# The last sequence's down blocks in full floats, with its two token halves finished apart

## The diff under test

The last sequence (`SEQ - 1`) no longer splits its blocks 0 to 3. Its six down blocks are float products with `down_unit`, which now holds all six scaled weight blocks; ScalarE scales the four new ones once (`scale_last_downs`), after the main loop and ahead of the drain. Their second square and their low part fall away. The sums of token tiles 0 and 1 go to `bank_y` and those of tiles 2 and 3 to `bank_a`; the last down block signals after each half. VectorE finishes each half by itself in `y_sb`, `stats[0]`, `mean_var[0]`, and GpSimd in `var_eps[0]` and `rstd[0]` (the buffers of the first layer norm), so `z_sb` and its statistics aren't used for the last sequence. VectorE normalises both halves, and the store of half 0 is issued ahead of that of half 1.

```diff
         down_parts = sb("down_parts", [P, 2, NS, E], F16)
-        down_unit = sb("down_unit", [P, max(NB - NS, 1), E])
+        down_unit = sb("down_unit", [P, NB, E])
         largest, largest_one = sb("largest", [P, 3]), sb("largest_one", [P, 1])
...
         floor2, over2 = sb("floor2", [P, 3]), sb("over2", [P, 3])
...
         bank_o, bank_y = pb("bank_o"), pb("bank_y")
+        half_bank = (bank_y, bank_a)
         bank_h = [pb("bank_h0"), pb("bank_h1")]
...
+        def is_split(q, b):
+
+            return b in SPLIT and not is_one_of(q, SEQ - 1)
+
         def after_r2_read(eng, q, b):
-            if b % NB in SPLIT:
+            if b % NB in SPLIT and not (b >= 0 and is_one_of(q, SEQ - 1)):
                 after(eng, r2_lo, NS, q.k, SPLIT.index(b % NB) + 1 + b // NB * NS)
...
                 after(eng, down_done, NB, q.k, b + 1)
...
                     load(s[k + 2])
+            store_half(s[SEQ - 1], 0)
             store_half(s[SEQ - 1], 1)
-            store_half(s[SEQ - 1], 0)
             sp.wait_ge(stored[0], 16 * (SEQ // 2 + 1))
...
                 pool.tensor_tensor(z_shift[:], neg_mean[:], rstd[1][:], ALU.mult).then_inc(z_scale, 1)
+
+            def z_rstd_half(q, h):
+                tiles = slice(2 * h, 2 * h + 2)
+                after(pool, z_stats, 1, q.k, h + 1)
+                if h == 0:
+                    after(pool, x1_set, 1, q.k, 1)
+                pool.tensor_tensor(var_eps[0][:, tiles], mean_var[0][:, tiles, 1], eps_ln[:, tiles], ALU.add).then_inc(z_scale, 1)
+                after(pool, z_scale, 4, q.k, 2 * h + 1)
+                pool.tensor_tensor(rstd[0][:, tiles], var_eps[0][:, tiles], minus_half[:, tiles], ALU.pow).then_inc(z_scale, 1)
...
             root_of_weight(s[SEQ - 1])
-            low_part(s[SEQ - 1], 0)
-            low_part(s[SEQ - 1], 1)
-            low_part(s[SEQ - 1], 2)
-            low_part(s[SEQ - 1], 3)
             z_rstd(s[SEQ - 2])
-            z_rstd(s[SEQ - 1])
+            z_rstd_half(s[SEQ - 1], 0)
+            z_rstd_half(s[SEQ - 1], 1)
...
         def _(act):
...
                 last.then_inc(parts_hi, 1)
-                for i, b in enumerate(WHOLE):
-                    act.mul(down_unit[:, i], down_sb[:, b], over2[:, 2:3]).then_inc(parts_hi, 1)
+                for b in WHOLE:
+                    act.mul(down_unit[:, b], down_sb[:, b], over2[:, 2:3]).then_inc(parts_hi, 1)
+
+            def scale_last_downs():
+
+                for b in SPLIT:
+                    last = act.mul(down_unit[:, b], down_sb[:, b], over2[:, 2:3])
+                last.then_inc(units_set, 1)
...
                 after(act, w_made, 1, q.k, 1)
...
                 after_r2_read(act, q, b - 3)
-                if b in SPLIT:
+                if is_split(q, b):
                     i = SPLIT.index(b)
...
                     after(act, down_done, NB, q.k, SPLIT[i - NSLOT] + 1 + (i - NSLOT) // NS * NB)
...
+            scale_last_downs()
             square(s[SEQ - 3], 4)
...
             square(s[SEQ - 3], 5)
...
-            def normalise_second_half(q):
-
-                after(dve, z_scale, 4, q.k, 2)
-                after(dve, z_set, 1, q.k, 0)
-                after(dve, stored[q.par], 16, q.half, 16)
-                for t in range(2, NT):
-                    last = dve.tensor_scalar(z_out[q.par][:, t, :], z_sb[:, t, :], mean_var[1][:, t, 0:1], rstd[1][:, t:t + 1],
+            def finish_half(q, h):
+
+                after(dve, down_done, NB, q.k, NB + h)
+                tokens_of = slice(2 * h * E, 2 * (h + 1) * E)
+                dve.scalar_tensor_tensor(out=y_sb[:].rearrange("p t e -> p (t e)")[:, tokens_of], in0=half_bank[h][:, tokens_of],
+                                         scalar=ffn_unit[:, 0:1], in1=x1[q.ring][:].rearrange("p t e -> p (t e)")[:, tokens_of],
+                                         op0=ALU.mult, op1=ALU.add).then_inc(z_sum, 1)
+                after(dve, z_sum, 1, q.k, h + 1)
+                for t in (2 * h, 2 * h + 1):
+                    last = dve.bn_stats(stats[0][:, t, :], y_sb[:, t, :])
+                last.then_inc(z_bn, 1)
+                after_alone(dve, z_bn, 1, q.k, h + 1)
+                for t in (2 * h, 2 * h + 1):
+                    last = dve.bn_aggr(mean_var[0][:, t, :], stats[0][:, t, :])
+                last.then_inc(z_stats, 1)
+
+            def normalise_half(q, h):
+
+                after(dve, z_scale, 4, q.k, 2 * h + 2)
+                if h == 0:
+                    after(dve, stored[q.par], 16, q.half, 16)
+                for t in (2 * h, 2 * h + 1):
+                    last = dve.tensor_scalar(z_out[q.par][:, t, :], y_sb[:, t, :], mean_var[0][:, t, 0:1], rstd[0][:, t:t + 1],
                                              ALU.subtract, ALU.mult)
-                last.then_inc(z_set, 1)
+                last.then_inc(z_half_set, 1)
...
                 route_link(C, 6)
...
             gated(s[SEQ - 1], 5)
-            add_experts(s[SEQ - 1])
-            z_sums(s[SEQ - 1])
-            z_statistics(s[SEQ - 1])
-            normalise_second_half(s[SEQ - 1])
+            finish_half(s[SEQ - 1], 0)
+            finish_half(s[SEQ - 1], 1)
+            normalise_half(s[SEQ - 1], 0)
+            normalise_half(s[SEQ - 1], 1)
...
         def _(pe):
...
                     after(pe, z_sum, 1, q.k, 0)
-                if b in SPLIT:
+                if b == 0 and is_one_of(q, SEQ - 1):
+                    pe.wait_ge(units_set, 1)
+                if is_split(q, b):
                     i = SPLIT.index(b)
...
                     for t in range(NT):
...
                     after(pe, r2_set, NB, q.k, b + 1)
+                    if b == 0 and is_one_of(q, SEQ - 1):
+                        after(pe, v_kept, 2, q.k, 1)
                     for t in range(NT):
-                        last = pe.matmul(bank_y[:, t * E:(t + 1) * E], r2[b % 3][:, t * P:(t + 1) * P],
-                                         down_unit[:, WHOLE.index(b)], start=(b == 0 and t == 0), stop=(b == NB - 1),
+                        bank = half_bank[t // 2] if is_one_of(q, SEQ - 1) else bank_y
+                        last = pe.matmul(bank[:, t * E:(t + 1) * E], r2[b % 3][:, t * P:(t + 1) * P], down_unit[:, b],
+                                         start=(b == 0 and (t == 0 or t == 2 and is_one_of(q, SEQ - 1))), stop=(b == NB - 1),
                                          skip_group_check=True)
+                        if b == NB - 1 and t == 1 and is_one_of(q, SEQ - 1):
+                            last.then_inc(down_done, 1)
                 last.then_inc(down_done, 1)
...
             def step(A, B, C, D):
```

More of the change, by code:

```diff
@@ L154, in layer_program @@
         stored = [sem(f"stored{i}") for i in range(2)]
-        parts_set, parts_hi, largest_set = sem("parts_set"), sem("parts_hi"), sem("largest_set")
+        parts_set, parts_hi, largest_set, units_set = sem("parts_set"), sem("parts_hi"), sem("largest_set"), sem("units_set")
         largest_turned, largest_spread = sem("largest_turned"), sem("largest_spread")
@@ L254, in store_half @@
             def store_half(q, h):
-                after(sp, (z_half_set, z_set)[h], 1, 0 if h == 0 else q.k, 1)
+                after(sp, z_half_set, 1, h, 1)
                 sp.dma_start(tokens(out, q.k)[:, 2 * h:2 * h + 2], z_out[q.par][:, 2 * h:2 * h + 2]).then_inc(stored[q.par], 16)
@@ L485, in normalise_z @@
                 last.then_inc(z_set, 1)
[L487 to L494, removed]
             def shared_relu(q, b):
@@ L614, in _ @@
             normalise_z(s[SEQ - 2])
-            normalise_first_half(s[SEQ - 1])
         @block.vector
```

## What the kernel has to compute

```python
q, k, v = (einsum('bte,fe->btf', X, W) + b for W, b in ((Wq, bq), (Wk, bk), (Wv, bv)))
scores = where(j > i, -inf, q @ k.T / sqrt(128))
x = layernorm(X + softmax(scores, axis=-2) @ v)          # over the queries, not the keys
s = sigmoid(x @ gate_weight.T)                           # 8 experts in 2 groups
w = 2.5 * normalised(top2(s + gate_bias, in the best group))
routed = sum_e w[e] * relu(x @ up[e].T)**2 @ down[e].T   # 8 experts, 64 wide
shared = relu(x @ shared_up.T)**2 @ shared_down.T        # 256 wide
out = layernorm(x + routed + shared)
```

## Baseline

| what | value |
|---|---|
| median of 3 runs | 295.25 us (293.68 to 297.23) |
| the profiled execution's own time | 295.66 us |
| its span, first to last instruction | 293.8 us |
| TensorE busy, share of the span | 272.5 us, 93% |
| VectorE | 242.1 us, 82% |
| ScalarE | 213.2 us, 73% |
| GpSimd | 164.9 us, 56% |
| mean granted TensorE clock | 0.980 of full speed |
| low parts on GpSimd (L301) | 64 of 1161 ns |

### Profiler output for the unedited kernel

One profiled execution on the slowest core, in us unless ns is written; L12 is line 12 of the kernel. 1 busy time (PEld: TensorE's weight loads), 2 busy tenths in 40 slices (PEclk: granted clock), 3 DMA queues, 4 the chain that ended last, 5 costly groups with the idle time before them and its releaser, 6 DMA issues.

```text
span 293.8 us, 7289 instructions
## 1 busy us (share of the span) xinstructions
PE 272.5 (93%) x2363; PEld 207.2 (71%) x2363; DVE 242.1 (82%) x889; ACT 213.2 (73%) x506; POOL 164.9 (56%) x287
## 2 busy tenths in 40 slices
PE   7875989999999999999999999999999999997960
PEld 6552847878777777778787777778787777784750
DVE  0786688988999998998889899899888999987533
ACT  2344386887868688787968687887968686888761
POOL 2003165766665674756666665756566656758652
PEclk9997799999999999999999999999999999999996
DMA  4602111021030303030120303030201201010102
GB/s 106 217 3 72 35 38 35 6 77 33 9 103 0 109 0 110 0 110 1 47 67 0 109 2 109 0 108 2 84 26 31 79 2 37 3 37 10 28 2 71
DMA packets 20693, 14.10 MB, mean 48 GB/s; under 512 B 1456, under 2 KB 18352, under 8 KB 20656
## 3 DMA queue, kind: packets, MB, share of 16 engines
q1 hardware_dynamic: 20224, 13.25, 15.8%
q10 hardware_dynamic: 432, 0.39, 0.4%
HBM read 9.45 MB, written 4.19 MB: 46 GB/s over the span
## 4 chain that ended last, share of the span: by engine, by line
PE 79%; POOL 4%; ACT 4%; DVE 2%; issue 1%; ACTq 0%; POOLq 0%; DVEq 0%
PE bank_h L1138 19%; PE bank_y L1149 13%; PE bank_o L1094 12%; PE bank_s L1081 10%; PE bank_y L1155 9%; PE bank_a L1057 4%; PE bank_a L1071 3%; PE bank_b L1121 2%; PE bank_o L1101 2%; PE bank_b L1071 2%; POOL r_parts L301 2%; PE bank_b L1112 1%; POOL rstd L339 1%; PE bank_s L1083 1%; ACT z_out L483 1%
## 5 line engine op out<-in xcount | busy, mean ns | idle before, releaser
L301 POOL TENSOR_TENSOR r_parts<-r,r_parts 128x512 f16<-128x512 f32 x64 | 73.6, 1161 | 7.0 <-ACT r_parts L509 6.9
L1138 PE MATMUL bank_h<-x1T,up_parts 128*128 128x512 f16 x276 | 72.0, 380 | 2.8 <-DVE g_sb L735 2.7
L507 ACT ACTIVATE r<-g_sb 128x512 f32<-128x512 f32 x64 | 40.1, 627 | 22.1 <-PE bank_y L1155 15.4
L1149 PEld LDWEIGHTS bank_y<-down_parts,r_parts 128*128 128x128 f16 x768 | 46.5, 98 | 10.2 <-POOL r_parts L301 2.9
L1149 PE MATMUL bank_y<-down_parts,r_parts 128*128 128x128 f16 x768 | 50.9, 219 | 2.4 <-POOL r_parts L301 2.4
L735 DVE SCALAR_TENSOR_TENSOR g_sb<-bank_h,rootT 128x512 f32<-128x512 f32 x60 | 40.9, 684 | 5.9 <-PE bank_h L1138 2.3
L1138 PEld LDWEIGHTS bank_h<-x1T,up_parts 128*128 128x128 f16 x276 | 25.0, 98 | 29.5 <-issue 10.3
L1081 PE MATMUL bank_s<-xT,wT 128*128 128x512 f32 (+3 forms) x120 | 42.4, 459 | 0.0
L1094 PE MATMUL bank_o<-vn,probsT 128*128 128x128 f32 x320 | 40.7, 284 | 0.5 <-DVE vn L768 0.5
L444 ACT ACTIVATE probsT<-bank_s,shift 128x512 f32<-128x512 f32 (+3 forms) x60 | 31.2, 522 | 11.3 <-DVE shift L758 11.2
L509 ACT ACTIVATE r_parts<-g_sb 128x512 f16<-128x512 f32 x64 | 39.3, 615 | 0.0
(11 more groups left out here) (129 smaller groups left out, 491.5 us busy)
## 6 DMA issues: line engine op xcount, KB each, us to landing
x_sb<-X SPq DMA_DIRECT2D x16, 256.0 KB, 2.9
xT<-XT SPq DMA_DIRECT2D x15, 256.0 KB, 3.0
out<-z_out SPq DMA_DIRECT2D x15, 256.0 KB, 2.4
up_sb<-up SPq DMA_DIRECT2D x1, 384.0 KB, 3.5
down_sb<-down SPq DMA_DIRECT2D x1, 384.0 KB, 4.4
xT<-XT ACTq DMA_DIRECT2D x1, 256.0 KB, 3.3
out<-z_out SPq DMA_DIRECT2D x2, 128.0 KB, 1.8
wk_sb<-Wk ACTq DMA_DIRECT2D x1, 64.0 KB, 2.0
```

The costliest lines, as they stand in the source:

```text
L301: pool.tensor_tensor(r2_parts[i % NSLOT][:, LO], r2[b % 3][:], r2_parts[i % NSLOT][:, HI], ALU.subtract)\
L507: act.activation(r2[b % 3][:], g_sb[b % 2][:], ACT.Square)
L1138: last = pe.matmul(up_bank(q, b)[:], up_parts[:, w, b], x1T[q.par][:, x], start=(n == 0), stop=(n == 2))
L1149: last = pe.matmul(bank_y[:, t * E:(t + 1) * E], r2_parts[i % NSLOT][:, r, t * P:(t + 1) * P], down_parts[:, w, i], start=(b == 0 and t == ...
```

## On the chip

Run time went down by 1.3%.

The changed kernel takes 292.25 us against 296.26 us of the kernel before in the same comparison: a ratio of 0.9872 as estimated from the runs, 95% interval 0.983 to 0.9915 (the quotient of the two medians is 0.9865). Its profiled execution took 292.06 us, with a span of 290.2 us (before: 295.66 and 293.8). Of the runs further down, one of the four of the kernel with its scalings done twice fell in a slower state (296.9 us): its median counts that run, its ratio doesn't.

The account below looks back on a forecast made before the run. The prediction took the last sequence's finish, waiting for the previous sequence's buffer, to bound the end: 2.8 us earlier, less about 0.5 for scalings, net gain 2.3, giving 292.9 us, range 291.2 to 294.4.

Parts of the forecast that it names:

- A change within 1%: Forecast outcome for the whole kernel: time within 1% of before, chance 0.62; faster by over 1% had 0.34, slower 0.04.
- What bounds the end: Drain: the last residual sum starts at 286.59, waiting for the buffer ScalarE still normalises, itself held by GpSimd's four low parts.
- What lifts that bound: Drain: removing four low parts and four squares, plus own buffers, leaves the last finish waiting only for TensorE; 2.8 us earlier.
- TensorE's last stretch: After the roots, about 278.1: six float down blocks at 1.0 us, one up block at 0.65; done 284.8, first half 284.3.
- The finish itself: Overlapping half finishes, normalised by about 288.7 if a power of two columns costs 0.7 to 1.0 us.
- The scalings: Four more ScalarE scalings after 258.2 cost 1.76 us; beyond idle time, about 0.5 us reaches the root and everything behind it.
- The way to slower: TensorE's float products expose 48 weight loads of 0.192 us: 9.2 us instead of 6.0, time 296.1; slower by over 1%, 0.04.

## Afterwards

### Why the prediction was right in its time and wrong in two of its steps

The forecast was 292.9 us, a net gain of 2.3, and the kernel took 292.25, which is inside the range given. The gain was larger than forecast: 3.5 us in the traces, 4.0 in the medians (296.26 less 292.25). That the time came closer than the gain is luck: the forecast counted from 295.25 us, and the kernel before took 296.26 in the comparison, which hides 1.0 of the 1.7 us by which the gain was missed. A change within 1% was called the likeliest; the ratio says 1.28%, with an interval from 0.85 to 1.7%, so that is unlikely but not excluded.

- *What bounds the end.* The forecast was that the last sequence's finish waits for a buffer in which ScalarE still normalises the sequence before, and that ScalarE waits in turn for GpSimd, which has four low parts to make first. The traces show this: before, VectorE's residual sum started at 286.59 after that wait, though TensorE was done at 285.82; after, it starts at 283.66 upon TensorE's first half. TensorE's own end lay only 0.77 us ahead of the old start, so it had to move as well, and did, by 1.76 us.
- *What lifts that bound.* The forecast named the missing low parts and the buffers of its own together. The main cause is the float blocks, because they take four low parts off GpSimd and four squares off ScalarE, and with that release the previous sequence's statistics (at 279.87 instead of 283.04) and TensorE's last blocks. Before, ScalarE stood idle for 1.61 us until GpSimd was done, and only then normalised; GpSimd in turn had waited 1.84 us for ScalarE's squares ahead of its third low part. No run takes the low parts away and keeps the squares, so the share of each stays open. With the float blocks alone the kernel took 292.82 us against 295.35, and the last normalised half came 2.43 us earlier, of 3.51 in all. With the halves and the buffers of its own alone, and the split blocks kept, it came 1.76 us earlier; the two overlap, so on top of the float blocks the halves and buffers bring 1.08. Of that, the buffers of its own are 0.50: with the halves finished in the shared buffer the end came that much later. The other 0.58 is the finish by halves, 4.30 us where the old one takes 4.88. Not tried is another way to release the buffer: those statistics ahead of the last two low parts in GpSimd's queue, with split blocks kept. An estimate from the trace before gives it little: the statistics could run from 279.87 to 281.63, the low parts would then start 0.8 us later than their 280.81, and TensorE would be done at about 286.6, as late as the sum started.
- *TensorE's last stretch: a term sized too long.* The forecast had 1.0 us for a float block, from 2.00 us for 16 matmul records (it calls them products; a float product has two records, a block eight), and so the first half at 284.3. It was there at 283.62. A block takes 0.89 us: a group of four records, half a block, starts 0.44 us after the one before (283.01 to 283.45), or 0.45. The 2.00 us held the end of the last record once, which is not paid per block; 40 records in one stretch took 4.63 us, 0.116 each, against 0.125. The estimate of 0.65 us for the up block held (278.79 to 279.44). A split block's twelve 16-bit products took 0.67 us (273.52 to 274.19 before), so a float block gives TensorE 0.22 us more to do, and it wins because TensorE was waiting: 1.87 and 0.28 us for low parts before two of the split blocks. The Trainium skill, "FP8 and Floating Point Precision", section "TensorE Precision Notes", has a float product go through the array in four passes. The trace agrees: a float block of 4 products and a split block of 12 both come to 0.056 us for each of 16 and of 12 passes.
- *The finish itself.* Forecast was 4.4 us from the first half's last product to the last normalised half, with a power of two columns at 0.7 to 1.0 us. It took 4.32 us, the power 0.69.
- *The scalings: the step that failed.* The forecast charged 0.5 us for the four scalings of down weights that the change adds to ScalarE's queue: 1.76 us, as twice the 0.88 of two normalising instructions, less 1.26 us of idle time. Measured, they hold the queue for 1.16 us, fit into that idle time, and the root's logarithm, where the forecast had the delay reach the path, starts when it did (262.82, before 262.84). Twice the time of two counts the overlap between neighbours too seldom: four normalisings in a row held the queue for 1.54 us (256.58 to 258.12 before). And they are dearer each: they have two operands per partition, scale and bias, and took 482 ns; the scaling has one, and took 388 ns, with 0.29 us from one to the next. The Trainium skill, "ScalarE: Activation LUTs", section "What ACT_TABLE_LOAD costs", states about 93 ns for each such operand and as much overlap between neighbours; the trace agrees, 482 less 388 is 94 ns, and 388 less 0.29 us is about 98. With the four scalings done twice the last half came 0.79 us later: the idle time had covered the first four, with 0.20 us left over.
- *The sum.* 0.76 us too little for TensorE's last stretch and the finish (last half normalised at 288.7 by the forecast, 287.94 measured) and 0.5 for scalings that cost nothing make up the difference between 2.3 and 3.5 us.
- *The way to slower.* The forecast's way to a slower kernel, float products that expose their weight loads, did not come about: the loads are still 192 ns each, yet a record starts every 0.11 us, so they run under the records before.

### What to carry to other kernels

At the end of a pipelined kernel the last item but one can hold the last: look at which engine still owes it work, and in what order that engine's queue has it. There a form that costs one engine more (float products, 0.22 us per block on TensorE) can win when it takes work off the engine whose queue the end waits for. Before charging an added instruction to the path, price it from a row with the same operands and as a step between neighbours, and set that against the idle time in its queue up to the next instruction that matters.

### What had not been expected

What sets these traces apart from one another, the drain aside, arises ahead of the main loop. The second sequence's attention was added to its input at 33.65 (before), 33.62 (changed), 35.14 (float blocks alone), 32.02 (halves alone), 32.49 (shared buffer) and 32.16 us (scalings twice), up to 3.1 us apart, and from there to the mark every one of them took 225.3 us (258.98 less 33.65, 260.47 less 35.14, 257.34 less 32.02). In the main loop a sequence takes 16.26 us in each. The page's row of granted clock, in tenths over 40 slices, dips at the start of the span each time and not in the same slice; here that of the changed kernel, of the float blocks alone, and of the shared buffer:

```profile
PEclk9998799999999999999999999999999999999999
```
```profile
PEclk9988999999999999999999999999999999999998
```
```profile
PEclk9799999999999999999999999999999999999998
```

The dip differs in length too: in stretches of 8 us, the granted clock of the kernel before is 0.62 from 24 to 32 us and 0.96 up to 40, that of the changed kernel 0.64 and 0.93, while each of the other four has one such stretch at 0.79 and the rest of the first 40 us at 1.00. But these four hold both the latest second sequence (float blocks alone) and the three earliest, so the length alone doesn't order them. Whether the dip's place sets the 3 us was not tried. It is as large as the whole gain of this change, so spans alone would have ranked these kernels wrongly: the shared buffer has the shorter span, 289.6 against 290.2 us, and the longer drain.
